# Longer runs of products, copies by ScalarE, and two-group transposes in a pairwise interaction kernel

**Trace summary.** The page is one execution under the profiler, slowest core; times in us unless marked ns, Lnnn a source line. Parts: engine busy times, 40 slices in busy tenths (PEclk is TensorE's granted clock), DMA queues, the critical chain, the costliest instruction groups (busy, mean ns, idle before and its releaser), DMA issues.

```text
span 434.8 us, 10124 instructions
## 1 busy us (share of the span) xinstructions
PE 428.8 (99%) x4308; PEld 286.2 (66%) x4308; DVE 300.4 (69%) x300; ACT 70.9 (16%) x154; POOL 232.2 (53%) x249
## 2 busy tenths in 40 slices
PE   8989999999999999999999999999999999999997
PEld 6656676667667776666767776666667777754442
DVE  4758677787787777787787777787788778850000
ACT  1221111011211101112201110112111010101121
POOL 4777777777777666666766666667666000000000
PEclk9989999999999999999999999999999999999999
DMA  8555354441221111111211111112151000000000
GB/s 245 163 144 136 85 171 130 125 113 26 41 42 27 37 23 26 35 26 23 42 38 24 35 24 24 35 26 38 32 180 35 5 2 14 2 2 1 0 2 0
DMA packets 16513, 23.62 MB, mean 54 GB/s; under 512 B 5778, under 2 KB 9618, under 8 KB 16340
## 3 DMA queue, kind: packets, MB, share of 16 engines
q1 hardware_dynamic: 8080, 14.72, 11.1%
q0 software_dynamic: 7808, 8.01, 10.1%
q10 hardware_dynamic: 580, 0.23, 0.2%
HBM read 20.85 MB, written 0.00 MB: 48 GB/s over the span
## 4 chain that ended last, share of the span: by engine, by line
PE 88%; POOL 7%; issue 2%; DMA 2%; ACT 0%
PE kp L572 48%; PE z_ps L589 25%; POOL raw L399 7%; PE kp L610 6%; PE tr_ps L556 5%; PE kp L616 3%; DMA ids_sb<-in_ids 1%; DMA raw<-in_tbl,ids_sb 1%; PE kp L623 0%; ACT prod L461 0%
## 5 line engine op out<-in xcount | busy, mean ns | idle before, releaser
L509 DVE TENSOR_TENSOR prod<-kp,pair 128x1024 f32<-128x1024 f32 x224 | 260.1, 1217 | 81.3 <-PE kp L572 81.3
L399 POOL DMA_INDIRECT raw<-in_tbl,ids_sb x244 | 231.7, 950 | 104.0 <-issue 65.2
L572 PE MATMUL kp<-pair,k_sb 64*128 64x256 f32 x1984 | 235.3, 386 | 0.0
L572 PEld LDWEIGHTS kp<-pair,k_sb 64*128 64x128 f32 x1984 | 185.8, 188 | 35.1 <-issue 7.0
L589 PE MATMUL z_ps<-prod,ones_sel 128*32 128x256 f32 x1984 | 120.3, 382 | 0.0
L589 PEld LDWEIGHTS z_ps<-prod,ones_sel 128*32 128x32 f32 x1984 | 58.1, 110 | 53.3 <-DVE prod L509 14.4
L417 ACT ACTIVATE pair<-tr_ps 128x256 f32<-128x256 f32 x63 | 24.2, 383 | 233.0 <-PE tr_ps L556 223.0
L519 DVE TENSOR_TENSOR prod<-kp,pair 128x512 f32<-128x512 f32 x48 | 30.0, 681 | 0.4 <-PE kp L572 0.4
L556 PEld LDWEIGHTS tr_ps<-ident,raw 128*128 128x128 f32 x122 | 12.3, 140 | 26.6 <-issue 26.6
L556 PE MATMUL tr_ps<-ident,raw 128*128 128x128 f32 x122 | 26.6, 300 | 2.2 <-DMA raw<-in_tbl,ids_sb 2.2
L610 PE MATMUL kp<-z_sb,k_sb 128*128 128x512 f32 x64 | 28.0, 596 | 0.0
(11 more groups left out here) (15 smaller groups left out, 20.4 us busy)
## 6 DMA issues: line engine op xcount, KB each, us to landing
k_sb<-in_kd SPq DMA_DIRECT2D x14, 512.0 KB, 3.7
raw<-in_tbl,ids_sb POOLq DMA_INDIRECT x244
pair<-pair SPq DMA_DIRECT2D x32, 64.0 KB
k_sb<-in_small SPq DMA_DIRECT2D x6, 256.0 KB, 6.6
k_sb<-in_w SPq DMA_DIRECT2D x1, 1024.0 KB
hot_ids_sb<-in_hot_ids SPq DMA_DIRECT2D x3, 256.0 KB, 5.8
k_sb<-in_kd SPq DMA_DIRECT2D x3, 256.0 KB, 5.0
z_sb<-in_dense SPq DMA_DIRECT2D x1, 512.0 KB, 3.6
```

The lines of the kernel that those rows point to most:

```text
L399: nc.gpsimd.indirect_dma_start(raw[:, r % RAW_RING, i, n, :], None, tables[f], bass.IndirectOffsetOnAxis(ap=ids_sb[:, 2 * b + i, f:f + 1], ...
L509: nc.vector.tensor_tensor(prod[:, u % PROD_RING, :, :].rearrange("p q (i n) -> p (q i) n", i=UNIT_SLOTS), kp[u % KP_RING][:, :, :].rearran ...
L572: last = nc.tensor.matmul(kp[u % KP_RING][:, q, i * WIDTH:(i + 1) * WIDTH], k_sb[rows, x, :], pair[rows, group_place(st, owner // 2), :], ...
```

**Starting point.**

| what | value |
|---|---|
| time, median of 3 (lowest to highest) | 436.88 us (436.38 to 437.0) |
| profiled execution, its own time | 436.63 us |
| profiled execution, span | 434.8 us |
| PE busy | 428.8 us, 99% of the span |
| DVE busy | 300.4 us, 69% |
| POOL busy | 232.2 us, 53% |
| ACT busy | 70.9 us, 16% |

**Reference program.**

```python
def _L0_rec_ref(emb_inputs, kernel):
    p = emb_inputs[:, ROW]
    q = emb_inputs[:, COL]
    kp = jnp.einsum('bpj,ipj->bpi', p, kernel)
    outputs = jnp.sum(kp * q, axis=-1)
    return outputs[:, None, :]
e = jnp.stack([tbl_0[ids[:, 0]], ..., tbl_31[ids[:, 31]]], axis=1)
z = _L0_rec_ref(e, L0_rec_kernel).reshape(1024, -1)
h = jnp.concatenate([z, dense_ctx], axis=1)
h = jnp.maximum(h @ W_top1 + b_top1, 0.0)
h = jnp.maximum(h @ W_top2 + b_top2, 0.0)
y = h @ W_top3
```

**Patch.** Batches hold eight units, except in the first chunk of 16 units, and a batch is summed behind the seventh unit of the next. In each run of products between two batches, the second and the fourth unit are copied by ScalarE from `kp` into their place in `prod`; VectorE multiplies them there in place, after the others of the run. Stages 1 to 3 transpose two groups per event. The gathers' second row behind such an event waits for products of a later unit.

```diff
-PROD_RING = 12
-LAG = 3
+PROD_RING = 15
+LAG = 7
-STAGES = (1, 1, 1, 1)
+STAGES = (1, 2, 2, 2)
-BATCH_UNITS = (4, 4, 4, 4)
+BATCH_UNITS = (8, 8)
+FIRST_BATCH_UNITS = (4, 4, 4, 4)
+SPILL_AT = (1, 3)
+PACE = 6
...
+def runs():
+    out = [[]]
+    for u in range(UNITS):
+        out[-1].append(u)
+        if BATCH_OF[u] and u == summed_behind(BATCH_OF[u] - 1):
+            out.append([])
+    return out
+def spilled_units():
+    return [run[i] for run in runs()[1:-1] for i in SPILL_AT if i + KP_RING < len(run)]
+SPILLED = spilled_units()
+DVE_ORDER = [u for run in runs() for u in [u for u in run if u not in SPILLED] + [u for u in run if u in SPILLED]]
+DONE_AT = {u: i + 1 for i, u in enumerate(DVE_ORDER)}
+def done_through(n):
+    return max(DONE_AT[u] for u in range(n))
...
-TRANSPOSE_AT = [0, 0, 0, 1, 2, 4, 7, 10, 13, 16, 19, 23, 27, 31, 35, 39, 43, 47, 51, 55, 59, 61, 65, 69, 73, 77, 81,
-                85, 89, 93, 97, 101, 105, 109, 113, 117, 121, 123, 127, 131, 135, 139, 143, 147, 151, 155, 159, 163,
-                167, 171, 175, 179, 183, 185, 189, 193, 197, 201, 205, 209, 213, 217, 221, 225]
+TRANSPOSE_AT = [0, 0, 0, 1, 2, 4, 7, 10, 13, 16, 20, 22, 27, 30, 35, 38, 43, 50, 55, 62, 69, 77, 85, 93, 101, 109,
+                117, 124, 131, 139, 147, 155, 163, 171, 179, 186, 193, 201, 209, 217]
+def gather_unit(r):
+    if r < RAW_RING:
+        return 0
+    e = EVENT_OF[r - RAW_RING]
+    st, k, n, raws = EVENT[e]
+    return TRANSPOSE_AT[e] + PACE if n == 2 and r - RAW_RING == raws[1] else 0
... (GpSimd)
+                if gather_unit(r):
+                    pool.wait_ge(kp_done, gather_unit(r))
... (ScalarE, after the evacuations and mixed copies of unit u)
+            def spill(u):
+                act.wait_ge(reduced, BATCH_OF[u - PROD_RING] + 1)
+                act.wait_ge(kp_done, u + 1)
+                nc.scalar.activation(prod[:, u % PROD_RING, :, :], kp[u % KP_RING][:, :, :],
+                                     ACT.Copy).then_inc(spilled, 1)
... (VectorE)
-            for u in range(UNITS):
+            for u in DVE_ORDER:
...
+                if u in SPILLED:
+                    dve.wait_ge(spilled, SPILLED.index(u) + 1)
+                    columns = prod[:, u % PROD_RING, :, :]
+                else:
+                    dve.wait_ge(kp_done, u + 1)
+                    columns = kp[u % KP_RING]
... (TensorE)
-                if u >= KP_RING:
-                    pe.wait_ge(prod_done, u - KP_RING + 1)
+                if u - KP_RING in SPILLED:
+                    pe.wait_ge(spilled, SPILLED.index(u - KP_RING) + 1)
+                elif u >= KP_RING:
+                    pe.wait_ge(prod_done, DONE_AT[u - KP_RING])
...
-                pe.wait_ge(prod_done, first + n)
+                pe.wait_ge(prod_done, done_through(first + n))
```

More of the change, by code:

```diff
@@ L139, in batches @@
             first, end = c, min(c + CHUNK_UNITS, SLOTS // UNIT_SLOTS)
-            for n in BATCH_UNITS:
+            for n in BATCH_UNITS if c or st else FIRST_BATCH_UNITS:
                 out.append((st, unit_at(st, 0) + first, min(n, end - first)))
@@ L161, in summed_behind, with one_factor @@
     return first + min(LAG, n) - 1
+def runs():
[5 more added lines that the diff above has]
+    return out
+def one_factor(u):
+    st = UNIT[u][0]
+    return len({factor_place(st, tile) for x in unit_slots(u) for tile in SLOT[x]}) == 1
+def spilled_units():
[5 more added lines that the diff above has]
+    return max(DONE_AT[u] for u in range(n))
 def chunk_end(st, c):
@@ L180, in mixed_free @@
               if tile[1][1] is not None and mixed_place(*tile[1]) in places]
-    return max(before) + 1 if before else 0
+    return done_through(max(before) + 1) if before else 0
 def gather_order():
@@ L308, in pairwise_tower @@
         prod_done = sem("prod_done")
+        spilled = sem("spilled")
         reduced = sem("reduced")
@@ L413, in evacuate @@
                 if st >= 2 and k == 0:
-                    act.wait_ge(prod_done, unit_at(st - 1, 0))
+                    act.wait_ge(prod_done, done_through(unit_at(st - 1, 0)))
                 act.wait_ge(transposed, e + 1)
@@ L445, in _ @@
                     mix_copies(st, m)
+                if u in SPILLED:
+                    spill(u)
             act.wait_ge(weights_in, 5 * 16)
@@ L494, in _ @@
                 make_hot(i)
-            for u in range(UNITS):
+            summed = 0
+            for u in DVE_ORDER:
                 st, s = UNIT[u]
-                if u < PROD_RING and u % HOT_UNITS == 0:
+                if u < HOT_UNITS * len(LOOKUP) and u % HOT_UNITS == 0:
                     dve.wait_ge(transposed, group_event(0, LOOKUP[u // HOT_UNITS]) + 1)
@@ L501, in _ @@
                     add_dense(st - 1)
-                if u >= PROD_RING and BATCH_OF[u - PROD_RING] != BATCH_OF[u - PROD_RING - 1]:
-                    dve.wait_ge(reduced, BATCH_OF[u - PROD_RING] + 1)
+                if u >= PROD_RING and BATCH_OF[u - PROD_RING] >= summed:
+                    summed = BATCH_OF[u - PROD_RING] + 1
+                    dve.wait_ge(reduced, summed)
                 tiles = [tile for x in unit_slots(u) for tile in SLOT[x]]
+                if u in SPILLED:
+                    dve.wait_ge(spilled, SPILLED.index(u) + 1)
[3 more added lines that the diff above has]
+                    columns = kp[u % KP_RING]
                 if len({factor_place(st, tile) for tile in tiles}) == 1:
@@ L507, in _ @@
                     place = factor_place(st, tiles[0])
-                    dve.wait_ge(kp_done, u + 1)
                     nc.vector.tensor_tensor(
                         prod[:, u % PROD_RING, :, :].rearrange("p q (i n) -> p (q i) n", i=UNIT_SLOTS),
-                        kp[u % KP_RING][:, :, :].rearrange("p q (i n) -> p (q i) n", i=UNIT_SLOTS),
+                        columns[:, :, :].rearrange("p q (i n) -> p (q i) n", i=UNIT_SLOTS),
                         pair[:, place:place + 1, :].broadcast_to([P, 2 * UNIT_SLOTS, WIDTH]),
@@ L519, in _ @@
                         last = nc.vector.tensor_tensor(prod[:, u % PROD_RING, :, i * WIDTH:(i + 1) * WIDTH],
-                                                       kp[u % KP_RING][:, :, i * WIDTH:(i + 1) * WIDTH],
+                                                       columns[:, :, i * WIDTH:(i + 1) * WIDTH],
                                                        pair[:, a:b + 1:b - a, :], ALU.mult)
@@ L599, in mlp_step @@
                 if i < KP_RING:
-                    pe.wait_ge(prod_done, UNITS + i - KP_RING + 1)
+                    pe.wait_ge(prod_done, DONE_AT[UNITS + i - KP_RING])
                 else:
```

**Estimate beforehand.** TensorE was taken to bound the kernel, never idling in the middle stages. Fewer batches, product stretches and events save 12.9 us, some 3 us is given back: net 10 us, 426.5 us, 8 times in 10 between 421 and 434.

**After the run.** New time over old: 0.9831, so faster.

The changed kernel takes 429.68 us (median of 8 runs, 428.64 to 430.51) against 436.94 us before: a ratio of 0.9831, 95% interval 0.9813 to 0.9849, or 7.3 us less. The profiled execution took 430.01 us, with a span of 428.2 us.

The account below looks back on a forecast made before the run.

Parts of the forecast that it names:

- same: Outcome class for the whole kernel's time, given a chance of 0.04, against faster 0.84 and slower 0.12.
- Together 12.9 us: On TensorE: fewer batches of sums 4.2 us, fewer product stretches 5.4 less 0.5 us, fewer transpose events 3.8 us.
- A merger: Two groups' transposes put in one TensorE event: saves an estimated 0.16 us each, 24 times, 3.8 us in all.
- A run of eight fits, with ScalarE's copies, barely: VectorE finishes eight products about 11.6 us after a run begins; the next run's first is ready near 12.2 us.
- the bound of 1.37 us: ScalarE's copy of 1,024 columns costs at most twice the 687 ns of 512 columns.
- The strongest way to slower: ScalarE's copies slow VectorE's reads or queue behind other ScalarE work; 10% more per product gives about 457 us; slower 0.12.
- VectorE and the gathers end behind this: In the middle stages' cycle of four units, 5.89 us on TensorE, VectorE and the gathers do not set the pace.
- Other misfits bring this to some 3 us: Allowance given back: mixed copies delay the second spill 0.3 us in about three runs a stage, other misfits the rest.

**Why the time fell by 7.3 us, and where the forecast held and failed.**

The main cause is that TensorE goes over from one kind of matmul to another less often. A cycle of eight units takes 11.29 us where two cycles of four took 11.78 us, with the same products and sums; a stage of 256 rows takes 87.7 us in place of 91.8. With half of stage 0's gathers left out in both kernels, so that no rows come late, the change is worth 433.21 - 420.73 = 12.5 us. Two-group events alone brought 3.35 us (436.77 to 433.42), so about 9.1 us are left for the longer runs with ScalarE's copies; they were not measured alone.

The Trainium skill, in "TensorEngine Tiling (Array Packing)", section Key Properties, states that changing the tiling mode drains TensorE. The traces agree in that each change costs time: each stretch of products (tiles of 64x128) carries 0.18 us beyond its units, each batch of sums (128x32) 0.14 us. That this time is a drain no row shows.

The measured 429.68 us lies in the forecast's range of 421 to 434 us, 3.2 us above its middle value of 426.5. What the change removes was priced right. What it gives back was priced too low and put down to another cause, so it is partly luck that an allowance of 3 us stood there at all. The chances fit the range less well: at a margin of 2% a ratio of 0.9831 is "same", to which the forecast gave 0.04, though its range reached up to 434 us.

Point by point:

- "Together 12.9 us" from 30 fewer batches and product stretches and 24 fewer events: right. The runs with half the gathers gave 12.5 us. A merger was estimated to save 0.16 us: an event of two groups takes 0.585 us by starts against 0.37 for one, so 2 x 0.37 - 0.585 = 0.155 us. (From 436.88 us, 12.9 us less and some 3 us given back make 427.0 us and not quite 426.5.)
- A run of eight fits, with ScalarE's copies, barely: right. A copy took 1.03 us, below the bound of 1.37 us that was taken from a row of 512 columns, and VectorE ended 11.5 us after a run began (215.66 to 227.18 us), as forecast at 11.6. With the copies left out the kernel took 451.84 us, 15.7 us more than the kernel before the change; so the runs need the copies.
- "The strongest way to slower", copies that slow VectorE's reads: did not occur. VectorE's product took 1.22 us before and after. (Its price of 457 us is not quite the sum given for it: 25 x 0.9 us on top of 436.9 us is about 459 us.)
- "VectorE and the gathers end behind this": this is the step that failed: it put the late rows at nothing. It holds in stages 1 to 3, where leaving out half of stage 0's gathers changed neither kernel's time from unit 62, the first of stage 1, to the end (320.3 us before the change, 309.8 us after it), but not in stage 0. GpSimd needs 5.0 us for the gathers of one group and has no pause there, before as after the change; a TensorE that does more products ahead of their sums, and wastes less time, asks for groups sooner than they land. In the profiled executions TensorE's waits for gathered rows rose from 2.2 to 5.7 us, and work behind them in a second stretch at the lower granted clock took 1.7 us more: 5.2 us. Leaving out half the gathers gave 3.9 us back before the change and 9.1 us after it, which is 5.1 us by another way.
- "Other misfits bring this to some 3 us", other copies of ScalarE's, within `pair`, that delay the second of a run's two copies among them: the size was too small, and the cause another. TensorE's matmuls waited for nothing but gathered rows (5.7 us) and, at the start, GpSimd (1.1 us). The 5.2 us given back are the late rows', in waits and at the lower clock. 12.5 - 5.2 = 7.3 us, the measured gain, where the forecast was 10.

The late rows are a matter of rate more than of the order of sums. With the sums of the first chunk and three events shifted by one unit the kernel still took 429.58 us, as the waits moved to other events, the first two-group event among them. With that event and the later ones moved back as well it took 425.83 us. Both slow stretches were gone from its profile, but the clock did not bring this gain: an execution with a mean granted clock of 0.992 took 426.11 us, and without the later events 429.25 to 429.64 us were taken at 0.992. Later events without the shifted sums were not run.

On the clock, the slow stretches average a granted 0.72 over 6 us, between its levels of 2.4 and 1.2 GHz, and in the profiles they came behind waits of 1.9 to 2.5 us. The length of a wait doesn't settle it. In the profile of the kernel with the later events five waits of up to 1.5 us each, 4.7 us in all, were followed by none, but two other executions of that kernel had a mean granted clock of 0.992 and 0.996. The kernel before, with one such stretch in its profile behind a wait of 1.86 us, ran at 1.0 in all seven executions of another round, and its time hardly differed: 436.63 us in the profile, 435.8 to 436.8 us at 1.0. A likely reason, which no run tested, is that in stage 0 the landing of rows sets the pace, so that time lost to the clock shortens the next wait. The Trainium skill, in "TensorE: Matmul & The Clock Gate", section "HAM oscillation — how this bites in real kernels", tells of DMA waits after which TensorE goes on at half its rate. The traces agree for the waits of 1.9 to 2.5 us just named; those of that section's example are longer.

**What to carry to other kernels.**

Where TensorE never idles, look for what it pays per change of matmul shape: fit time against the number of records in a stretch, and the remainder at zero is the price of a change. When that price is cut, redo the schedule of everything that has a rate of its own, such as gathers, by time and not by position: an event that was on time at a unit is early once the units come faster. And test a shortfall by taking the supply's cost away in both kernels, the old and the new; the difference of differences says how much of the gain it took (5.2 of 12.5 us here).

**What the runs showed of the hardware that was not expected.**

ScalarE copied 128x1024 float32 from PSUM to SBUF in 1.03 us, against 0.60 us for 512 and 0.38 us for 256 columns, so its cost per column falls with width, and the forecast's bound of 1.37 us was far above it. VectorE's product of 1,024 columns took 1.22 us whether its first factor lay in PSUM or in SBUF. Behind a wait of some 2 us on TensorE, work at the lower granted clock took 1.7 us more (64 records of sums 5.35 us where they take 3.66, 32 of products 5.41 us where they take 3.73). Yet whole executions of one kernel at a mean granted clock of 0.992 and of 1.0 lay within 0.54 us of each other (426.11 against 425.57 and 426.02 us).
